# A second buffer for ternary weights: the second weight loaded during the first attention, the third in two halves

### What does this kernel compute?

```python
x = x + L0_attention(layernorm(x), ctx)                 # x: 8 x 100 x 256
x = x + L0_moe(layernorm(x))                            # 8 experts, top 1, and a shared one
x = x + L1_attention(layernorm(x), ctx)                 # 16 heads over 1444 keys
x = x + L1_ffn(layernorm(x), w_gate, w_up, w_down, ln)  # 256 -> 1024 -> 256

# inside L1_ffn each of its three weights (256K numbers) becomes ternary:
def weight_quant(w):
    s = 1.0 / clip(mean(abs(w)), EPS, None)
    return clip(round(w * s), -1.0, 1.0) / s
```

### What does the change do?

`fw` becomes two tiles. `fw0` stands where `fw` stood, and `fw1` takes the place of `wq1_low`, the first half of a weight whose last reader is the eighth head product (`qb_product` at 8) in the middle of the first attention. The first ternary weight goes to `fw0` and the second to `fw1`; both are issued ahead of the stage, the second once `qb_product` has reached 8. The third goes to `fw0` again, its two halves of columns (512 KB each) issued behind the stores of tiles 6 and 7, once the first is quantised. Each buffer has its own semaphore, and each weight arrives in two transfers. TensorE's and VectorE's order of work is the same.

```diff
+TERNARY_AT = (6, 7)
-        fw = place("fw", [128, 2 * F1])
+        fw = [place("fw0", [128, 2 * F1])]
         wq1_n = [place("wq1_low", [QK, GH, D])]
+        cursor[0] -= size_of([QK, GH, D], F32)
+        fw += [place("fw1", [128, 2 * F1])]
...
-        def load_ternary(sp, i):
-            if i:
-                sp.wait_ge(w_scaled, i)
-            sp.dma_start(fw[:, :], ternary_w[i]).then_inc(ld_f, 16)
+        def load_ternary(sp, i, part):
+            if i == 1:
+                sp.wait_ge(qb_product, GH)
+            elif i == 2:
+                sp.wait_ge(w_scaled, 1)
+            cols = slice(F1 * part, F1 * part + F1)
+            sp.dma_start(fw[i % 2][:, cols], ternary_w[i][:, cols]).then_inc(ld_f[i % 2], 16)
...
             load_shared(sp)
-            load_ternary(sp, 0)
+            for part in range(2):
+                load_ternary(sp, 0, part)
+            for part in range(2):
+                load_ternary(sp, 1, part)
 
             sp.wait_ge(qb_product, NH)
...
                 store_slots(sp, t)
-                if t in (2, 7):
-                    load_ternary(sp, 1 if t == 2 else 2)
+                if t in TERNARY_AT:
+                    load_ternary(sp, 2, TERNARY_AT.index(t))
...
-                dve.wait_ge(ld_f, 16 * (i + 1))
-                nc.vector.tensor_reduce(wcol[:, i:i + 1], fw[:, :], AX.X, ALU.add, apply_absolute_value=True)\
+                dve.wait_ge(ld_f[i % 2], 32 * (i // 2 + 1))
+                nc.vector.tensor_reduce(wcol[:, i:i + 1], fw[i % 2][:, :], AX.X, ALU.add, apply_absolute_value=True)\
```

More of the change, by code:

```diff
@@ L364, in build @@
         ld_st1, ld_st2, ld_wo, ld_amat = sem("ld_st1"), sem("ld_st2"), sem("ld_wo"), sem("ld_amat")
-        ld_f = sem("ld_f")
+        ld_f = [sem(f"ld_f{i}") for i in range(2)]
         ld_e = [sem(f"ld_e{i}") for i in range(EBUF)]
@@ L1788, in weight_sum @@
             def weight_sum(i):
-                dve.wait_ge(ld_f, 16 * (i + 1))
-                nc.vector.tensor_reduce(wcol[:, i:i + 1], fw[:, :], AX.X, ALU.add, apply_absolute_value=True)\
+                dve.wait_ge(ld_f[i % 2], 32 * (i // 2 + 1))
+                nc.vector.tensor_reduce(wcol[:, i:i + 1], fw[i % 2][:, :], AX.X, ALU.add, apply_absolute_value=True)\
                   .then_inc(w_abs, 1)
             def quantise_weight(i, part):
+                w = fw[i % 2]
                 if part == 0:
@@ L1800, in quantise_weight @@
                     step(nc.vector.reciprocal(winv[:, i:i + 1], wmean[:, i:i + 1]))
-                    step(ts(fw[:, :], fw[:, :], winv[:, i:i + 1], 1.0, ALU.mult, ALU.min))
+                    step(ts(w[:, :], w[:, :], winv[:, i:i + 1], 1.0, ALU.mult, ALU.min))
                 elif part == 1:
-                    step(ts(fw[:, :], fw[:, :], -1.0, ROUND, ALU.max, ALU.add))
+                    step(ts(w[:, :], w[:, :], -1.0, ROUND, ALU.max, ALU.add))
                 else:
-                    ts((wgT, wuT, wdT)[i][:, :, :].rearrange("p c n -> p (c n)"), fw[:, :], ROUND, None, ALU.subtract).then_inc(w_scaled, 1)
+                    ts((wgT, wuT, wdT)[i][:, :, :].rearrange("p c n -> p (c n)"), w[:, :], ROUND, None, ALU.subtract).then_inc(w_scaled, 1)
             for k in range(2 * FM):
```

### What did one profiled run look like?

The page is one execution under the profiler, slowest core; times in us unless marked ns, Lnnn a source line. Parts: engine busy times, 40 slices in busy tenths (PEclk is TensorE's granted clock), DMA queues, the critical chain, the costliest instruction groups (busy, mean ns, idle before and its releaser), DMA issues.

```text
span 868.1 us, 15502 instructions
## 1 busy us (share of the span) xinstructions
PE 808.3 (93%) x5850; PEld 597.3 (69%) x5850; DVE 577.5 (67%) x1118; ACT 381.1 (44%) x853; POOL 453.8 (52%) x466
## 2 busy tenths in 40 slices
PE   8888799999987999999999999999999999999986
PEld 6666566988775767776767677677676766766545
DVE  4688542142486866777787777878778777886545
ACT  3588512222301455544543544554454454445441
POOL 3000039000230778768767767776776776567640
PEclk9999969999998999999999999999999999999998
DMA  8820236889101000000000000100000000000000
GB/s 303 265 104 2 69 117 236 306 298 345 39 21 37 1 1 29 11 1 11 28 2 10 23 10 2 33 11 1 11 23 11 10 8 10 1 15 11 3 13 10
DMA packets 21465, 53.04 MB, mean 61 GB/s; under 512 B 7434, under 2 KB 15892, under 8 KB 18576
## 3 DMA queue, kind: packets, MB, share of 16 engines
q1 hardware_dynamic: 20368, 50.42, 17.1%
q0 software_dynamic: 1024, 1.64, 0.6%
HBM read 45.80 MB, written 5.36 MB: 59 GB/s over the span
## 4 chain that ended last, share of the span: by engine, by line
PE 69%; DVE 13%; ACT 7%; issue 5%; DMA 4%; POOL 1%; SPq 0%; POOLq 0%; ACTq 0%; DVEq 0%
PE ps L1136 15%; PE ps L1148 12%; PE ps L1116 7%; PE ps L1054 6%; PE ps L998 4%; PE ps L1173 3%; PE ps L1059 3%; PE ps L1082 3%; PE ps L1011 3%; ACT sm L1406 2%; DMA xs<-xs_scratch 2%; DVE nm L1887 2%; DVE xyz L1858 2%; PE ps L847 1%; DVE xyz L1854 1%
## 5 line engine op out<-in xcount | busy, mean ns | idle before, releaser
L603 POOL TENSOR_TENSOR acc<-acc,pt 120x800 f32<-120x800 f32 (+1 forms) x157 | 299.1, 1905 | 90.2 <-ACT pt L1586 58.0
L1586 ACT ACTIVATE pt<-ps 120x400 f32<-120x400 f32 (+1 forms) x384 | 189.9, 505 | 224.1 <-PE ps L1136 213.4
L1887 DVE TENSOR_REDUCE nm<-ps 128x1 f32<-128x482 f32 (+1 forms) x336 | 213.8, 656 | 104.7 <-PE ps L1116 102.7
L1136 PE MATMUL ps<-qh,khl 128*120 128x400 f32 (+1 forms) x384 | 157.5, 410 | 10.3 <-ACT pt L1586 7.1
L1148 PE MATMUL ps<-pt,kv 120*64 120x400 f32 (+1 forms) x768 | 143.9, 510 | 0.0
L1116 PE MATMUL ps<-khl,qh 128*128 128x482 f32 (+1 forms) x336 | 131.5, 393 | 6.1 <-DVE nm L1887 5.2
L1136 PE MATMUL ps<-ql,kh 65*120 65x400 f32 (+1 forms) x384 | 133.5, 348 | 0.0
L1136 PEld LDWEIGHTS ps<-qh,khl 128*120 128x120 f32 (+1 forms) x384 | 70.4, 183 | 57.4 <-issue 32.3
L1148 PEld LDWEIGHTS ps<-pt,kv 120*64 120x64 f32 (+1 forms) x768 | 50.4, 137 | 64.2 <-issue 55.1
L625 POOL TENSOR_TENSOR rstd<-veps,mhalf 100x1 f32<-100x1 f32 (+2 forms) x21 | 14.0, 668 | 128.2 <-DVE veps L1719 85.4
L1136 PEld LDWEIGHTS ps<-ql,kh 65*120 65x120 f32 (+1 forms) x384 | 70.8, 184 | 5.0
(11 more groups left out here) (255 smaller groups left out, 1187.0 us busy)
## 6 DMA issues: line engine op xcount, KB each, us to landing
ew<-in_expert_w_dram SPq DMA_DIRECT2D x14, 1536.0 KB, 7.0
fw<-in_ternary_w_dram SPq DMA_DIRECT2D x3, 1024.0 KB, 10.0
spread<-inv_scratch SPq DMA_DIRECT2D x30, 100.0 KB, 2.7
craw<-in_ctx_dram SPq DMA_DIRECT2D x8, 360.0 KB
woT<-in_wo_t_dram SPq DMA_DIRECT2D x1, 2048.0 KB, 15.1
xs_scratch<-zero SPq DMA_DIRECT2D x1, 1792.0 KB, 8.9
xs<-xs_scratch SPq DMA_DIRECT2D x14, 128.0 KB, 6.4
ys_scratch<-ysb SPq DMA_DIRECT2D x14, 128.0 KB, 6.8
```

Source lines behind the costliest of these rows:

```text
L603: nc.gpsimd.tensor_tensor(total[r, :, :], before[r, :, :], pt[j % PT_BUF][r, :, :], ALU.add).then_inc(p_added, 1)
L1136: last = mm(ps[0:key_rows(t), k % 2, 0:HT], lhs[:, keys], rhs[:, HT * a:HT * a + HT], start=first, stop=not first)
L1586: nc.scalar.activation(pt[j % PT_BUF][0:rows, k % 2, :], ps[0:rows, k % 2, 0:HT], ACT.Exp).then_inc(p_ready, 1)
L1887: nc.vector.tensor_reduce(nm3[0:w, i, n:n + 1], ps[0:w, 3 + m % 2, 0:MN], AX.X, ALU.max).then_inc(m_reduced, 1)
```

### How fast was the old version?

| What | Value |
|---|---|
| median of 3 runs | 868.83 us (864.57 to 871.96) |
| the profiled execution | 869.82 us, span 868.1 us |
| busy over the span | PE 93%, DVE 67%, POOL 52%, ACT 44% |
| granted TensorE clock, mean | 0.977 |
| DMA rate in 40 slices of 21.7 us, the first ten | 303, 265, 104, 2, 69, 117, 236, 306, 298, 345 GB/s |
| `xs` loads, issue to landing, median | 6.4 us (128 KB each) |
| `fw` loads, issue to landing, median | 10.0 us (1024 KB each) |
| `ew` loads (expert weights), median | 7.0 us (1536 KB each) |

### What was predicted before the run?

The prediction took TensorE to set the pace in the expert tiles, with transfers close behind. Its sum was 868.8 - 4.5 - 0.3, about 864 us, the second weight's terms being 3.7 and 0.8; the range was 860 to 868.

### What happened to the run time?

Change in run time: -0.49%.

| | before | after |
|---|---|---|
| median | 871.11 us (20 runs, 864.57 to 883.56) | 866.60 us (20 runs, 860.75 to 876.70) |
| ratio to before | | 0.9951, 95% interval 0.9931 to 0.9970 |
| span of the profiled execution | 868.1 us | 859.2 us |
| granted clock, mean of that execution | 0.977 | 0.987 |
| store of tile 2 to store of tile 6 | 27.06 us | 23.79 us |

What follows compares the result with a forecast made beforehand.

Steps and rivals of the forecast that it cites:

- VectorE's wait: Expert tiles: VectorE's wait for the ternary weight ended with the same transfers as TensorE's stop, so it isn't counted again.
- The queue ahead of the tokens: Expert tiles: a 1 MB ternary load delays tokens queued behind it; TensorE stops 2.91 us before tile 6, 1.95 before 11.
- first term: Store of tile 3 to tile 4: of 4.14 us over the undisturbed 5.53, some 0.4 stay and about 3.7 go.
- the slower step behind it: Expert tiles, the step behind the slow one from tile 3 to tile 4: perhaps 0.8 us gone.
- The third weight: Loaded in halves: two stops of about 1 us at tiles 10 and 11 replace one of 2; gain 0 to 1 us.
- The early load: Second weight loaded between about 75 and 87 us, where the page has 2 GB/s, so nothing there is in its way.
- The clock after a stop: Expert tiles: the first stop, 2.91 us, costs more than itself, since the clock averaged 0.92 in its stretch.
- the gain of the stage reaches the end: After the expert tiles: the following work waits for the stage's last store, so the stage's gain reaches the kernel's end.

### Why the prediction of 864 us held, and which of its steps did not

The prediction was 864 us, in a range of 860 to 868, a gain of 4.8 us on the 868.83 us known then. Measured were 866.60 us, with the kernel before at 871.11 us in the same runs: a gain of 4.5 us by the medians and 4.3 by the ratio. The sum came out near, one term of it was too large, and part of the agreement is luck, as the last paragraph of this section shows.

**The main cause.** The gain comes from loading the second ternary weight early, out of the transfers of the expert tiles. With that move alone, and the third weight still loaded whole, the kernel took 867.18 us, ratio to before 0.9954 (0.9929 to 0.9978), against 0.9951 and 0.9923 for the whole change in two sets of runs. With the third weight's halves alone it took 871.05 us in the same rounds, ratio 0.9982 (0.9953 to 1.0012).

The move removes two waits at once: TensorE's for the tokens of tile 6, which stood behind the weight's megabyte, and VectorE's for the weight itself. In the traces either of them is enough to hold the stage. From the store of tile 2 to that of tile 6 the kernel before took 27.06 us and the changed one 23.79 and 24.97. With a spare megabyte, which nobody reads, put back behind the store of tile 2, and VectorE's weight in time, it was 27.52; with the tokens issued ahead of the ternary weight, and the weight late, 28.34.

The measured times bear out less than that. With one spare megabyte the kernel took 867.97 us, ratio 0.9954 (0.9927 to 0.9981), and so kept its gain, although its profiled execution shows the whole stop. With two it took 872.88 us against 866.38 for the changed kernel, and the gain was gone. So the early load is shown as the cause, and so is a price for bytes ahead of the tokens when there are two megabytes of them. How the gain divides between TensorE's wait for tokens and VectorE's wait for its weight stays open, and the times point to a larger share for VectorE's than the traces do.

**The queue ahead of the tokens.** The prediction said that TensorE stops for the tokens of tile 6 because a megabyte stands ahead of them in the same queue. For the stop itself this held: it was 2.91 us before and 1.15 and 1.04 after; one spare megabyte made it 3.49 and two 6.07, with VectorE's weight there in time in both. The Trainium skill (DMA: Bandwidth & Descriptors, Two DMAs through the same engine are not ordered) says that within one queue of one DMA engine descriptors start in order, though a later one may complete before an earlier one has finished writing; the growth by 2.3 to 2.6 us per megabyte agrees with the start in order.

**The size of the first term.** The prediction took 3.7 us for the slow step from the store of tile 3 to that of tile 4, by letting it fall from 9.67 us to 0.4 above the 5.53 of an undisturbed step. That was too large. The step fell to 6.90 us in one trace of the changed kernel and to 6.89 in another, so 2.8 us went and 1.4 stayed above 5.53, because a stop of 1.15 or 1.04 us before tile 6 remains with no ternary load in the queue. For the slower step behind it the prediction took 0.8 us; it lost 0.64 and 0.48. In the second trace a stop of 0.95 us before tile 8, which the kernel before did not have, gave some of it back. From the store of tile 2 to that of tile 6 the changed kernel won 3.27 us in the one (27.06 to 23.79) and 2.09 in the other (24.97), where the prediction had 4.5.

**VectorE's wait.** The prediction left VectorE's 7.30 us wait for the same weight out of the sum, because it ended with the same transfers. For the sum that did no harm, as the change removes both waits. As a picture of what bounds the stage it was incomplete: the two waits run side by side and ended 0.35 us apart (174.99 and 175.34 us of the span). With the ternary loads of the kernel before issued behind the tokens, TensorE waited 1.32 us for tokens and then 2.63 us for VectorE's sum, and the kernel took 870.61 us, ratio 0.9982 (0.9948 to 1.0016), no gain. Of the orders tried, only the early load removed both.

**The third weight.** The prediction expected two stops of about 1 us in place of one of 2, and a gain of 0 to 1 us. In the changed kernel's first trace they were 0.79 and 0.74 us, and the stretch from the store of tile 6 to that of tile 9 fell from 18.97 to 18.54 us; in its second trace they were 0.30 and 0.55, and the stretch took 17.88. But with the halves alone one stop of 2.90 us stood there in their place and the stretch took 21.41 us, with one spare megabyte (and the halves) 21.47, and with the second weight early and the third whole 20.58. What halving is worth in the measured time stays open; no run tells it from nothing.

**The early load.** The prediction said that nothing stands in its way in the first attention. The load came at 63.88 us, earlier than the 75 us it named, and the attention's chain was as long as before, 59.03 us against 59.04.

**The clock after a stop.** The prediction said that the stop of 2.91 us costs more than itself, since the clock falls: part of that stood in the 4.14 us that the slow step had over 5.53, and 0.8 us were for the step behind. This held. In the kernel before, the granted clock was 0.67 in the 3 us behind the stop and 0.83 in the next 4.3; behind the stop of 1.15 us of the changed kernel it stayed at 1.00. These rows are of the kernel before (the stop itself, and the two stretches behind it), and then of the changed one, behind its stop:

```profile
core 0: us, PE busy (x) PEld busy (x) DVE busy (x) ACT busy (x) POOL busy (x), PEclk, DMA share, GB/s
172.40:175.30 2.90, 0.03 (x1) 0.00 (x0) 0.31 (x1) 0.00 (x0) 0.00 (x0) 1.00 1.01 403
175.30:178.30 3.00, 2.96 (x10) 2.47 (x11) 2.57 (x2) 0.38 (x1) 0.00 (x0) 0.67 0.86 341
178.30:182.60 4.30, 4.30 (x34) 4.29 (x33) 1.61 (x3) 0.98 (x2) 0.00 (x0) 0.83 0.55 180
```

```profile
170.20:172.20 2.00, 2.00 (x12) 1.79 (x12) 0.00 (x0) 0.38 (x1) 0.00 (x0) 1.00 0.95 358
172.30:176.00 3.70, 3.70 (x36) 3.70 (x35) 1.61 (x3) 0.98 (x2) 0.00 (x0) 1.00 0.74 237
```

Behind the stop of 6.07 us, with two spare megabytes, the granted clock was 0.50 over 4 us, and eight matmuls of a down projection took 3.62 us there and 1.89 at the full clock. The Trainium skill (TensorE: Matmul & The Clock Gate, Part 1: The HAM clock gate) says that the array runs at 1.2 or 2.4 GHz by how busy it has been. The 0.50 agrees with the lower level, and by that rule the means between are stretches with both.

**The rest, and the luck in it.** The measured gain was 4.3 us by the ratio in the first set of runs and 6.7 in the second (871.12 × 0.0077), by the medians 4.5 and 4.7, and the two traces of the changed kernel show 3.7 and 46.03 - 42.85 = 3.2 us of it between the stores of tiles 2 and 9. That the remainder comes from the change was not shown. The changed kernel's first profiled execution was 3.4 us ahead at the store of tile 2, with a granted clock of 0.79 between 110 and 125 us where the kernel before had 0.61. But the kernel with two spare megabytes, which has the same program up to there, had 0.59, and the one with the halves alone, without the early load, had 0.90: this stretch differs from execution to execution. Behind the store of tile 9 all eight profiled executions took between 655.8 and 659.4 us, in no order of the kernels (657.6 before, 655.8 and 658.6 in the two of the changed one), which bears out, within that spread, the prediction's step that the gain of the stage reaches the end. So a first term that was 1.2 to 2.4 us too large stood against a remainder that nobody had forecast, and that the sum came out near is in part luck.

### What carries over to other kernels?

A large prefetch that shares a queue with small transfers which the pacing engine needs soon is a candidate for a stretch where DMA idles, and a region whose last reader is done by then can hold it; here that was worth 0.5%. Before only reordering the queue, ask who else waits for the moved transfer: here a second wait ended within half a microsecond of the first, and moving the transfer behind the tokens gained nothing. A spare copy of a suspected cost tests it by itself. When the time that it gives is unclear, doubling it shows whether the cost exists, but not what the single one is worth; for that, the single one has to be run more often.

### What was not expected of the hardware?

The transfers reach more than the 377 GB/s that I worked with: in the stop of the kernel before DMA moved 403 GB/s at a share of 1.01, and with two spare megabytes 431 at 1.04, over 6 us. The Trainium skill (DMA: Bandwidth & Descriptors, Where 436 GB/s comes from) gives 435 GB/s for the SBUF ports and about 358 for the HBM side, which is half of a stack's 716 for each of two cores and which it says binds between HBM and SBUF. The first agrees with the 431. The second doesn't bind in these stretches, whose transfers all go between HBM and SBUF with one core at work, and there the measurement decides.

One spare megabyte made the profiled execution's expert stage 3.7 us longer (27.52 against 23.79 us in the first stretch), while the median of its ten runs was 3.0 us below that of before, and only 1.4 and 1.6 us above the changed kernel's of two other sets of rounds, a difference that the intervals don't tell from nothing. A single trace of such a kernel is one draw: of two traces of the changed kernel one has a stop of 0.95 us before tile 8 and the other has none.
